# Experts of a routed feed-forward layer: rows of a block without a token are bounded out of the gather and of the scatter-add

### What does this kernel compute?

```python
idx, w = _route(xf, Wr, br)                       # xf: [2048, 512]; 6 of 32 experts for each token
gate = jnp.zeros((T, E)).at[jnp.arange(T)[:, None], idx].add(w)
def step(acc, ew):
    w1, w2, g = ew                                # w1: [256, 512], w2: [512, 256]
    h = jnp.square(jax.nn.relu(xf @ w1.T)) @ w2.T
    return acc + g[:, None] * h, None
acc, _ = jax.lax.scan(step, jnp.zeros_like(xf), (W1, W2, gate.T))
x = x + jnp.tanh(g_ffn[0]) * (shared(xf) + acc)
```

### Which lines change?

One table of indices, `row_token`, serves both the gather and the scatter-add. A row without a pair has the index 2049 + p - 1, beyond the last token (2047); each indirect DMA gets that as its bound (`bounds_check`), and rows beyond it are left out without an error. The conversion of `row_sum` is gone, and the gather's table now passes through one operation more. Rows that are left out of a gather keep what the buffer held, so GpSimd sets the eight gather buffers to zero at the start of routing.

```diff
@@ -1296,7 +1296,7 @@
         token_i, number_i, number = sb("token_i", [P, NT], I32), sb("number_i", [P, P], I32), sb("number", [P, P])
         at_row, at_block = ([sb(f"{n}{i}", [P, TOP, P]) for i in range(3)] for n in ("at_row", "at_block"))
         dump_i, dump = sb("dump_i", [P, 1], I32), sb("dump", [P, 1])
-        nobody, sum_f, token_f = (sb(n, [P, BLOCKS]) for n in ("nobody", "sum_f", "token_f"))
+        nobody, sum_f = (sb(n, [P, BLOCKS]) for n in ("nobody", "sum_f"))
         block_i, block_f = sb("block_i", [BLOCKS, 1], I32), sb("block_f", [BLOCKS, 1])
         passed, begun, rounds, rounds_up, rounds0, slot_at = (
             sb(n, [BLOCKS, width]) for n, width in (("passed", EXPERTS), ("begun", 1), ("rounds", 1), ("rounds_up", 1), ("rounds0", 1), ("slot_at", 1)))
@@ -1309,7 +1309,7 @@
         step, consts, counted, tokens_done = (
             sem(f"r_{n}") for n in ("step", "consts", "counted", "tokens_done"))
         row_spread, tabled, slot_done, slot_turned = (sem(f"r_{n}") for n in ("row_spread", "tabled", "slot_done", "slot_turned"))
-        own_done, own_spread, order_done = (sem(f"r_{n}") for n in ("own_done", "own_spread", "order_done"))
+        own_done, own_spread, order_done, xg_cleared = (sem(f"r_{n}") for n in ("own_done", "own_spread", "order_done", "xg_cleared"))
 
         with nc.Block() as block:
             @block.sync
@@ -1332,11 +1332,14 @@
 
                 pool.affine_select(out=before_mask[:], in_=before_mask[:], compare_op=ALU.is_ge, fill=0.0, base=-1,
                                    pattern=[[1, P]], channel_multiplier=-1).then_inc(consts, 1)
+                for i in range(GATHERS):
+                    pool.memset(xg[i][:], 0.0).then_inc(xg_cleared, 1)
+                pool.wait_ge(xg_cleared, GATHERS)
                 pool.wait_ge(tokens_done, 1)
                 for i in range(FIRST):
                     pool.indirect_dma_start(out=xg[i][:], out_offset=None, in_=xn_scr,
                                             in_offset=bass.IndirectOffsetOnAxis(ap=row_token[:, i:i + 1], axis=0),
-                                            compute_op=ALU.bypass).then_inc(x_in[i], 16)
+                                            compute_op=ALU.bypass, bounds_check=NT * P - 1, oob_is_err=False).then_inc(x_in[i], 16)
 
             @block.tensor
             def _(pe):
@@ -1475,17 +1478,15 @@
 
                 dve.wait_ge(tabled, NT)
                 tokens = table_ps[:, 0:BLOCKS]
-                then(dve.tensor_scalar(token_f[:], tokens, 1.0, 0.0, ALU.subtract, ALU.max))
-                dve.tensor_copy(row_token[:], token_f[:]).then_inc(tokens_done, 1)
                 then(dve.tensor_scalar(nobody[:], tokens, 0.0, dump[:], ALU.is_equal, ALU.mult))
                 then(dve.scalar_tensor_tensor(sum_f[:], tokens, -1.0, nobody[:], ALU.add, ALU.add))
-                then(dve.tensor_copy(row_sum[:], sum_f[:]))
+                dve.tensor_copy(row_token[:], sum_f[:]).then_inc(tokens_done, 1)
                 for u in range(W_RAW):
                     for c in range(W_CHUNK):
                         split_low(dve, u, c, w_raw, w_hi, w_lo, w_high, w_low)
 
@@ -1536,17 +1537,17 @@
                 for n in range(FIRST, GATHERS):
                     pool.indirect_dma_start(out=xg[n][:], out_offset=None, in_=xn_scr,
                                             in_offset=bass.IndirectOffsetOnAxis(ap=row_token[:, n:n + 1], axis=0),
-                                            compute_op=ALU.bypass).then_inc(x_in[n], 16)
+                                            compute_op=ALU.bypass, bounds_check=NT * P - 1, oob_is_err=False).then_inc(x_in[n], 16)
                 for b in range(BLOCKS):
                     pool.wait_ge(y_kept, b + 1)
                     wait(pool, added[b % 2], 16 * (b // 2))
-                    pool.indirect_dma_start(out=sums_scr[b % 2], out_offset=bass.IndirectOffsetOnAxis(ap=row_sum[:, b:b + 1], axis=0),
-                                            in_=y[b % DEEP][:], in_offset=None, compute_op=ALU.add).then_inc(added[b % 2], 16)
+                    pool.indirect_dma_start(out=sums_scr[b % 2], out_offset=bass.IndirectOffsetOnAxis(ap=row_token[:, b:b + 1], axis=0),
+                                            in_=y[b % DEEP][:], in_offset=None, compute_op=ALU.add, bounds_check=NT * P - 1, oob_is_err=False).then_inc(added[b % 2], 16)
                     n = b + GATHERS
                     if n < BLOCKS:
                         pool.indirect_dma_start(out=xg[b % GATHERS][:], out_offset=None, in_=xn_scr,
                                                 in_offset=bass.IndirectOffsetOnAxis(ap=row_token[:, n:n + 1], axis=0),
-                                                compute_op=ALU.bypass).then_inc(x_in[b % GATHERS], 16)
+                                                compute_op=ALU.bypass, bounds_check=NT * P - 1, oob_is_err=False).then_inc(x_in[b % GATHERS], 16)
                 for i in range(2):
                     pool.wait_ge(added[i], 16 * BLOCKS // 2)
 
```

### What does the profiler show before the change?

How to read it: one execution, slowest core, us unless ns; L and a number is a source line. 1 busy time by engine, 2 the same in 40 slices (tenths; PEclk the granted TensorE clock), 3 DMA queues, 4 the chain that set the end, 5 groups by cost and what they waited for, 6 DMA issues and landing times. The chain is left out here.

```text
span 1460.6 us, 27153 instructions
## 1 busy us (share of the span) xinstructions
PE 1277.6 (87%) x7520; PEld 901.1 (62%) x7521; DVE 963.0 (66%) x1870; ACT 713.5 (49%) x1280; POOL 538.8 (37%) x460
## 2 busy tenths in 40 slices
PE   4998799999999999957999843599999999999960
PEld 4787344444444444425777633498888888988850
DVE  6875567777777777717665459866666666667633
ACT  3333177777777777742222201065555555555520
POOL 2333122212221212121121210257677777777740
PEclk9999589999999999978999966899999999999985
DMA  6778678878998999544333111199999999999969
GB/s 201 195 204 221 189 207 216 206 206 240 208 217 225 224 222 207 159 150 145 119 107 114 52 50 58 53 238 217 222 228 215 223 224 225 224 217 224 163 95 345
DMA packets 190989, 272.11 MB, mean 186 GB/s; under 512 B 39584, under 2 KB 107168, under 8 KB 186816
## 3 DMA queue, kind: packets, MB, share of 16 engines
q1 hardware_dynamic: 155936, 184.70, 45.6%
q0 software_dynamic: 32672, 82.33, 27.0%
q10 hardware_dynamic: 2304, 4.20, 0.7%
HBM read 160.79 MB, written 109.84 MB: 185 GB/s over the span
## 5 line engine op out<-in xcount | busy, mean ns | idle before, releaser
L673 DVE TENSOR_REDUCE a_tops<-a_top_ps 128x1 f32<-128x512 f32 x512 | 329.7, 686 | 127.8 <-PE a_top_ps L734 127.8
L627 ACT ACTIVATE a_probs<-a_logit_ps 128x1024 f32<-128x1024 f32 x256 | 257.6, 1024 | 70.0 <-PE a_logit_ps L744 68.7
L1543 POOL DMA_INDIRECT sums_scr<-e_y,row_sum x128 | 202.3, 1580 | 89.9 <-DMA sums_scr<-e_y,row_sum 39.6
L734 PE MATMUL a_top_ps<-k_op,q_op 48*128 48x512 f32 x512 | 187.2, 519 | 3.5 <-DVE a_tops L673 3.4
L597 POOL TENSOR_TENSOR a_less_hi<-a_minus,a_one 4x512 fp32r<-4x512 f32 x32 | 33.0, 1030 | 358.8 <-ACT a_minus L633 358.8
L1625 PE MATMUL e_h_ps<-w_hi,e_xT_lo 128*128 x512 | 150.1, 293 | 2.3 <-issue 1.0
L734 PEld LDWEIGHTS a_top_ps<-k_op,q_op 48*128 48x128 f32 x512 | 79.2, 190 | 117.8 <-DVE a_tops L673 79.4
L1547 POOL DMA_INDIRECT xg<-xn_scr,row_token x120 | 136.7, 1139 | 36.6 <-issue 29.9
L1627 PE MATMUL e_h_ps<-w_lo,e_xT_hi 128*128 x512 | 145.8, 285 | 0.0
L1626 PE MATMUL e_h_ps<-w_hi,e_xT_hi 128*128 x512 | 145.6, 284 | 0.0
L1564 ACT ACTIVATE e_relu<-e_h_ps 128x256 f32<-128x256 f32 x128 | 49.3, 385 | 194.0 <-PE e_h_ps L1627 194.0
(11 more groups left out here) (304 smaller groups left out, 2544.2 us busy)
## 6 DMA issues: line engine op xcount, KB each, us to landing
wt_scr<-a_w_turned SPq DMA_DIRECT2D x32, 1024.0 KB, 4.2
w_raw<-wt_scr SPq DMA_DIRECT2D x128, 256.0 KB, 5.2
w_raw<-in_L_ffn_W SPq DMA_DIRECT2D x32, 512.0 KB, 4.7
a_w_raw<-in_L_ffn_W SPq DMA_DIRECT2D x32, 512.0 KB, 4.9
q_op<-qT_scr SPq DMA_DIRECT2D x192, 64.0 KB, 4.4
k_op<-kT_scr SPq DMA_DIRECT2D x192, 64.0 KB, 4.6
sums_scr<-m_zeros POOLq DMA_DIRECT2D x18, 256.0 KB, 2.3
p_x<-in_x SPq DMA_DIRECT2D x4, 1024.0 KB, 11.1
```

The lines of the kernel that those rows point to most:

```text
L627: act.activation(probs[s % 2][:, 2 * slot:2 * slot + 2, :].rearrange("p j q -> p (j q)"), logit_ps[slot][:], ACT.Exp, scale=1.0 / math.sqr ...
L673: dve.reduce_max(tops[i][:, head, c:c + 1], top_ps[odd][:], AX.X).then_inc(top_found, 1)
L734: pe.matmul(top_ps[odd][:], q_op[i][rows, pair, c * P:(c + 1) * P], k_op[i][rows, pair, :], start=True, stop=True).then_inc(top_scored, 1)
L1543: pool.indirect_dma_start(out=sums_scr[b % 2], out_offset=bass.IndirectOffsetOnAxis(ap=row_sum[:, b:b + 1], axis=0), in_=y[b % DEEP][:], i ...
```

### How fast was the old version?

| | us |
|---|---|
| median of 3 runs | 1461.55 (1459.91 to 1464.97) |
| the profiled execution, its own time | 1462.28 |
| its span | 1460.6 |
| TensorE busy | 1277.6 (87%) |
| VectorE busy | 963.0 (66%) |
| ScalarE busy | 713.5 (49%) |
| GpSimd busy | 538.8 (37%) |
| gathers and scatter-adds (software queue of the DMA) | 27.0% of 16 engines' span |

### Faster or slower?

New time over old: 0.9952, so close to no change.

The changed kernel takes 0.9952 of the time of the kernel before, 95% interval 0.9931 to 0.9974: 0.48% less, about 7 us (3.8 to 10.1). Medians of 8 runs each: 1456.65 us (1452.48 to 1461.17) after, 1464.9 us (1459.91 to 1468.41) before. The profiled execution after took 1456.91 us, its span is 1455.3 us, 5.3 us shorter than that of before.

What follows compares the result with a forecast made beforehand. The prediction took TensorE to set the expert stage's pace, with stops from VectorE's wait for scatter-adds. It summed 1461.5 - 10 (stage) - 2 (end) + 0.3 (routing) to about 1450, and predicted 1451 us, range 1440 to 1483.

Steps and rivals of the forecast that it cites:

- An undisturbed block takes 3.47 us, and the stage loses 15 us against that: Expert stage: TensorE sets the pace at 3.47 us a block; the mean is 3.59, so about 15 us are lost.
- What loses them is VectorE's wait for the scatter-add of block b - 4: Expert stage: VectorE idles 52.3 us for that landing before writing `y`; a 0.73 us wait stops TensorE 0.61 us.
- the 3.2 us that the prediction gave GpSimd for a block: Expert stage: scatter-add 1.58 us, gather 1.14 and about 0.5 of issue, against TensorE's 3.47 us.
- Lighter queues shorten the landing: Expert stage: leaving out about a quarter of the rows should shrink the 5.9 us to landing below what VectorE's wait needs.
- Two thirds of the 15 us, 10 us: Expert stage: the share of TensorE's lost time that the change was to win back, 10 us.
- 2 us at the end, 0.3 us lost in routing: Last scatter-adds, mostly or wholly empty, land some 2 us sooner; one more operation on the gather's table costs 0.3 us.
- The zeroing: Start of routing: setting the gather buffers to zero falls into GpSimd's wait for the table.
- the term of the stage: Expert stage: the 10 us gain in the forecast's sum.
- GpSimd's instructions could become a quarter longer: Expert stage: GpSimd would need 3.9 us a block and set the pace, about 40 us more, to 1500; slower had 0.25.
- that rival: Expert stage: the case of GpSimd's longer instructions setting the pace, the strongest way to a slower kernel; slower had 0.25.

### Why was the prediction right in direction and wrong in its mechanism?

**The main cause.** The kernel became 0.48% faster (0.26 to 0.69), because the rows left out take bytes from the DMA engines (0.98 to 0.89 full in mid-stage), so scatter-adds land after 5.5 us instead of 5.9, and GpSimd, which may issue the scatter-add of block b only when that of block b - 2 has landed, waits less for that: 33.0 us instead of 46.3. The stage from the first to the last write of `y` fell from 455.0 to 448.9 us. What shows that the gain is one of waits: with four sums instead of two (GpSimd's wait for landings gone) and with TensorE's register read once, the change takes nothing from this stage, 437.2 us against 437.3 in the kernel before with the same two edits, though it still lowers the DMA share from 1.01 to 0.90. That GpSimd's chain carries a gain by itself shows with the register read once alone: TensorE then stops almost only for gathers, and the change takes these waits from 16.2 to 11.1 us and the stage from 453.7 to 448.0. In the kernel as it is, TensorE hardly stops for gathers (1.6 us before, 0.5 after); what it gained there lies mostly at its register loads (the idle time that the profile calls "issue", ahead of the weight loads of the two products, fell from 22.6 to 17.4 us). How GpSimd's earlier work shortens these was seen and not tested by itself.

**"An undisturbed block takes 3.47 us, and the stage loses 15 us against that": right.** With four sums and one register load the kernel before took 16 us less, and TensorE was busy 340.00 us of 340. Its blocks took 3.44 us in the mean, 17.7 us less in the stage.

**"What loses them is VectorE's wait for the scatter-add of block b - 4": wrong.** This is the step that failed. The profile put 52.3 us of idle time, in 96 pieces, down to a landing that had long happened: in every block the write of `y` began 4.5 us or more after it. With eight buffers `y` that wait could not exist any more; the profile still showed 48.2 us of it and the kernel was not faster (ratio 1.0041). Each piece, about 0.5 us, is VectorE's own sequencer that loads the number of the expert into a register (286 ns in the median) and computes an address from it (190 + 57 ns). Where it grew to 0.73 us ahead of a stop of TensorE, what VectorE hands to TensorE next, the low part of `x`, was on time all the same: its instruction began at 1205.89 us, 3.46 us after that of the block before (1202.43). The stop of 0.61 us, which ended at 1206.47, held TensorE's own register load (0.40 us from 1205.53) and the address arithmetic behind it. The engine that does wait for landings is GpSimd, for the scatter-add two blocks back, 46.3 us in the stage; the 3.2 us that the prediction gave GpSimd for a block have no term for it. So the direction came out partly by luck: the change shortened a landing that another engine waited for.

**What holds the stage instead.** Two things at nearly the same pace. TensorE's sequencer reads the slot of its weights from SBUF, 0.28 us at best but 0.47 in the median and up to 1.05, and TensorE stands still at it: with the load made once for all blocks, its idle time by "issue" (17.9 and 4.7 us ahead of the two products) was gone. GpSimd's chain is two instructions (1.58 and 1.14 us), about 0.5 us of issue, and the landing of the scatter-add of block b - 2. Taking the loads away alone left the stage at 453.7 us (the kernel was 0.43% slower), and TensorE waited for gathers (16.2 us in 20 waits); taking the landing wait away alone, with four sums instead of two, gave 447.8; both together gave 437.3. The two are not independent: with four sums GpSimd's gather moved from the load ahead of the first product to the load ahead of the second, the median of the first fell from 467 to 288 ns, and that of the second rose from 287 to 498. The Trainium skill's page "DMA: Bandwidth & Descriptors" puts, under "Latency and other measured facts", the floor of such a load (`tensor_load`) at about 600 ns; here 283 ns was the shortest, so the measurement decides.

**"Lighter queues shorten the landing": right, and it was the way to the gain.** Rows left out of one kind of transfer shorten the other too: with the bound on the gathers alone, the untouched scatter-adds landed after 5.5 us in the median instead of 5.9. The Trainium skill's page "DMA: Bandwidth & Descriptors" says, under "Issuing engines are not separate DMA queues", that transfers of all issuing engines run and interleave on the same 16 DMA engines. Here GpSimd issues both kinds, so these runs show it for the transfers of one engine alone.

**"Two thirds of the 15 us, 10 us": too much.** The stage gave 6.1 us in the trace. A landing shorter by 0.4 us ends only the waits of those blocks in which the landing came last, and most of what TensorE loses stayed. By the starts of its matmuls, the stretch of a block with the first register load lost 11.4 us before and 10.9 after (the load's median went from 467 to 434 ns only); the stretch with the second lost 5.1 and 1.8.

**"2 us at the end, 0.3 us lost in routing": 1.5 and 1.1.** The last scatter-adds are nearly empty and land after 2.7 us at best instead of 4.6. Routing got longer by more than the one operation on the table: the operations took 0.4 us longer in all, and GpSimd's first gather began 0.99 us after the table was ready instead of 0.27. The bound on the gather alone costs the same 1.1 us, the bound on the scatter-add alone none. The zeroing cost nothing, as forecast: it took 3.99 us, and GpSimd still waited 60.9 us for the table behind it.

**The sum.** Forecast were 11.7 us less, measured 7 (3.8 to 10.1): the direction held, the size was two thirds too high, and the miss lies in the term of the stage, 10 us for 6.1 in the trace.

**"GpSimd's instructions could become a quarter longer": they did not.** The scatter-add's median went from 1577 to 1578 ns, the gather's from 998 to 1056. But that rival looked at the right engine. The 0.06 us a block are a price that the gather's bound pays on a chain that is a limit. The scatter-add's bound has one too: where GpSimd had waited for `y`, the instruction began 0.28 us after the write at the soonest without the bound, and 0.78 with it. Weighed against the bytes saved, the bound on the gather alone brought no gain to be told (ratio 0.9986, 0.9968 to 1.0004), that on the scatter-add alone 0.36% (0.16 to 0.56).

**What stays open.** With four sums alone, where GpSimd no longer waits for landings, the change still took 3.4 us from the stage of the trace (3.1 us by the medians, with intervals that overlap). Nothing is left once the register loads are gone too, and the traces place the remainder at them: the load ahead of the second product took 498 ns in the median without the change and 288 with it, and of the loads between 975 and 1400 us 96 began during a gather of GpSimd without it and 77 with it. Why the change moves them apart was not shown. Each length of a stage is of one execution, and the kernel with eight buffers `y`, no faster over its runs, had a stage 3.6 us shorter in its trace, so these differences are less sure than the ratios.

### What carries over to other kernels?

Before a wait in the profile is priced, look at the sequencer's own instructions ahead of it: many idles of one nearly constant length (96 of about 0.5 us in 128 blocks here) can be a register load and an address, whatever semaphore the profile names, and the time from the named landing to the instruction (4.5 us or more here) tells that it wasn't the landing. A stage in which two chains run at nearly the same pace gives back a part or nothing when one of them is relieved (7.3 us with GpSimd's landing wait gone, 1.3 with TensorE's register loads gone in a kernel that was slower as a whole) and far more when both are (17.7), so an estimate by one chain must be cut by what the other allows. Full DMA engines (a share of 0.98 to 1.01 here) need not be the limit: look for who waits for a landing, and give that one another buffer.

### What did the runs show of the hardware?

- A row left out by the bound still costs a packet and GpSimd's time: 32672 packets of the software queue before and after, 82.33 MB and 65.08 MB; the scatter-add's instruction took 1577 ns before and 1578 after, and the gather's rose by 58 ns.
- An indirect DMA with the bound starts later behind a wait of GpSimd: the first gather 0.99 us after its table was ready, against 0.27 without; the scatter-add 0.78 us after the write of `y` at the soonest, against 0.28.
- A register load from SBUF by TensorE's sequencer takes 283 ns or up to 1116 in the kernel before. Between 975 and 1400 us, the loads ahead of the first product took 0.62 us in the mean where they began while GpSimd ran a gather (73 of them) and 0.35 otherwise (45). With four sums instead of two the gather fell on the load ahead of the second product, and the long loads were there: 0.62 us in the mean during a gather (90 of them), 0.29 otherwise (30). So the long loads move with the gather; what in it delays them was not tested.
